# A's rows fetched by indirect DMA, W's table on the middle partitions, W and B loaded through ScalarE's queue

### Which function is being tuned?

```python
# x [128, 64, 1024], A [8, 1024, 16], B [8, 16, 1024], W [16, 64, 64], all float32
B_sel, A_sel = B[adapter_ids], A[adapter_ids]
Bx = einsum('bni,bri->bnr', x, B_sel)
x = x + einsum('bnr,bor->bno', Bx, A_sel)          # low rank, scaling 1
x = x + einsum('bct,bcd->bdt', x, W[mix_ids])      # mix of the 64 rows
```

### What does the change do?

A's table is no longer held in SBUF. VectorE works out, from the ids spread over all partitions, the row of DRAM that each partition of `a_sel` needs, and GpSimd issues one indirect DMA for each quad (128 rows of 2 KB); from the second quad on it first waits for the x of that quad's first pair. W's table lies on partitions 32 to 95, and `pick_w` works in parts of 32 partitions, four operations for a pair where there were two. W and B are loaded through ScalarE's queue; the x of pair 0 comes in two halves with a semaphore each. `pick_w` calls are moved ahead of copies, `sum_bx(2)` stands behind `add_low_rank(0)`, half of a later `sum_bx` stands behind `add_low_rank`, and four filler matmuls stand between the first turns and the first `mix`.

```diff
--- before.py
+++ after.py
@@ -19,7 +19,7 @@
 ROWS = P // QUAD
 
 
-IDLE = 31
+IDLE = (31, 4)
 
 
 TURNED = 8
@@ -41,8 +41,7 @@
     quadrant = [slice(j * ROWS, (j + 1) * ROWS) for j in range(QUAD)]
 
 
-    PART = BANK // 2
-    a_home = [(quadrant[0], slice(0, PART)), (quadrant[2], slice(PART, BANK))]
+    w_home = slice(ROWS, ROWS + C)
 
     with ExitStack() as ctx:
         def sb(name, shape, dt=F32):
@@ -59,9 +58,13 @@
         parity = sb("parity", [P, H])
         ids_raw = sb("ids_raw", [1, 2, batches], I32)
         ids = sb("ids", [1, 2, batches], I32)
-        a_table = sb("a_table", [P, adapters, PART])
+        spread_raw = sb("spread_raw", [P, batches], I32)
+        spread = sb("spread", [P, batches], I32)
+        place_raw = sb("place_raw", [P, 1], I32)
+        place = sb("place", [P, 1])
+        a_row_of = sb("a_row_of", [P, quads], I32)
         b_table = sb("b_table", [P, adapters, K, R])
-        w_table = sb("w_table", [C, mixes, C])
+        w_table = sb("w_table", [P, mixes, C])
         idle_rows = sb("idle_rows", [P, P], mybir.dt.bfloat16)
         unread = sb("unread", [1, 1])
 
@@ -90,10 +93,15 @@
         fold_ready = sem("fold_ready")
         parity_ready = sem("parity_ready")
         idle_ready = sem("idle_ready")
-        a_loaded, b_loaded, w_loaded = sem("a_loaded"), sem("b_loaded"), sem("w_loaded")
+        b_loaded, w_loaded = sem("b_loaded"), sem("w_loaded")
+        spread_loaded, spread_ready = sem("spread_loaded"), sem("spread_ready")
+        place_counted, place_ready = sem("place_counted"), sem("place_ready")
+        a_rows_known = sem("a_rows_known")
+        a_fetched = [sem(f"a_fetched{q}") for q in range(quads)]
+        x_first = [sem(f"x_first{h}") for h in range(H)]
         x_loaded = [sem(f"x_loaded{p}") for p in range(pairs)]
         xt_loaded = [sem(f"xt_loaded{p}") for p in range(turned_pairs, pairs)]
-        a_picked, b_picked, w_picked = sem("a_picked"), sem("b_picked"), sem("w_picked")
+        b_picked, w_picked = sem("b_picked"), sem("w_picked")
         xt_turned = [sem(f"xt_turned{h}") for h in range(H)]
         xt_copied = [sem(f"xt_copied{h}") for h in range(H)]
         bx_summed = sem("bx_summed")
@@ -131,13 +139,11 @@
                 sp.dma_start(x_t_direct[:, p - turned_pairs].rearrange("t (h n) c -> t h n c", h=H), x_turned[:, at]
                              ).then_inc(xt_loaded[p - turned_pairs], 16)
 
-            load(0)
-            sp.dma_start(w_table[:], w_rows).then_inc(w_loaded, 16)
-            sp.dma_start(b_table[:], b_cols).then_inc(b_loaded, 16)
+            for h in range(H):
+                cols = slice(h * BANK, (h + 1) * BANK)
+                sp.dma_start(x_pair[:, 0, cols], x[0:PAIR, :, cols].rearrange("b c t -> (b c) t")
+                             ).then_inc(x_first[h], 16)
             load(1)
-            for home, cols in a_home:
-                sp.dma_start(a_table[home], a_rows[:, :, :, cols].rearrange("r h a t -> (r h) a t")
-                             ).then_inc(a_loaded, 16)
             for p in range(2, pairs):
                 if p >= turned_pairs:
                     load_turned(p)
@@ -160,21 +166,23 @@
             for kind, top in enumerate((adapters, mixes)):
                 nc.gpsimd.tensor_scalar(ids[:, kind, :], ids_raw[:, kind, :], 0, top - 1,
                                         ALU.max, ALU.min).then_inc(ids_ready, 1)
-            pool.wait_ge(ids_ready, 2)
-            adapter_of = loaded_ids(pool, 0, adapters)
-
-            pool.wait_ge(a_loaded, 16 * len(a_home))
+            nc.gpsimd.iota(place_raw[:], [[0, 1]], base=0, channel_multiplier=adapters).then_inc(place_counted, 1)
+
+
+            pool.wait_ge(a_rows_known, QUAD)
             for q in range(quads):
-                for j in range(QUAD):
-                    for home, cols in a_home:
-                        last = nc.gpsimd.tensor_copy(
-                            a_sel[quadrant[j], q, cols].rearrange("k (n t) -> k n t", n=1),
-                            a_table[home, bass.ds(adapter_of[QUAD * q + j], 1), :])
-                last.then_inc(a_picked, 1)
+                if q >= 1:
+                    pool.wait_ge(x_loaded[PAIR * q], 16)
+                nc.gpsimd.indirect_dma_start(
+                    a_sel[:, q, :], None, a_rows.rearrange("r h a t -> (r h a) t"),
+                    bass.IndirectOffsetOnAxis(ap=a_row_of[:, q:q + 1], axis=0)).then_inc(a_fetched[q], 16)
 
         @block.scalar
         def _(act):
             act.dma_start(ids_raw[:], ids_rows).then_inc(ids_loaded, 16)
+            act.dma_start(spread_raw[:], ids_rows[:, 0, :].to_broadcast([P, batches])).then_inc(spread_loaded, 16)
+            act.dma_start(w_table[w_home], w_rows).then_inc(w_loaded, 16)
+            act.dma_start(b_table[:], b_cols).then_inc(b_loaded, 16)
             act.wait_ge(idle_ready, 1)
             nc.scalar.copy(unread[:], idle_rows[0:1, 0:1])
 
@@ -237,11 +245,27 @@
             def pick_w(p):
 
                 for b in range(PAIR):
-                    last = nc.vector.tensor_tensor(
-                        w_mix[rows_of[b], p, :].rearrange("q (n d) -> q n d", n=1),
-                        w_table[:, bass.ds(mix_of[PAIR * p + b], 1), :],
-                        identity[0:C, 0:C].rearrange("q (n d) -> q n d", n=1), ALU.add)
+                    for part in range(C // ROWS):
+                        last = nc.vector.tensor_tensor(
+                            w_mix[quadrant[PAIR * b + part], p, :].rearrange("q (n d) -> q n d", n=1),
+                            w_table[quadrant[1 + part], bass.ds(mix_of[PAIR * p + b], 1), :],
+                            identity[quadrant[1 + part], w_home].rearrange("q (n d) -> q n d", n=1), ALU.add)
                 last.then_inc(w_picked, 1)
+
+            def find_a_rows():
+
+                dve.wait_ge(place_counted, 1)
+                nc.vector.tensor_copy(place[:], place_raw[:]).then_inc(place_ready, 1)
+                dve.wait_ge(spread_loaded, 16)
+                nc.vector.tensor_scalar(spread[:], spread_raw[:], 0, adapters - 1, ALU.max, ALU.min
+                                        ).then_inc(spread_ready, 1)
+                dve.wait_ge(place_ready, 1)
+                dve.wait_ge(spread_ready, 1)
+                for j in range(QUAD):
+                    nc.vector.tensor_scalar(a_row_of[quadrant[j]],
+                                            spread[quadrant[j]].rearrange("q (n j) -> q j n", j=QUAD)[:, j, :],
+                                            place[quadrant[j]], -j * ROWS * adapters, ALU.add, ALU.add
+                                            ).then_inc(a_rows_known, 1)
 
             def copy_xt(p):
 
@@ -268,18 +292,20 @@
                 dve.wait_ge(out_summed, q + 1)
                 nc.vector.tensor_copy(y[:, QUAD * q + j, :], ps_out[:, j, :]).then_inc(y_by_dve, 1)
 
-            copy_xt(0)
+            find_a_rows()
             dve.wait_ge(w_loaded, 16)
             pick_w(0)
+            copy_xt(0)
             pick_w(1)
+            pick_w(2)
             copy_xt(1)
-            pick_w(2)
             pick_w(3)
             copy_bxt(0)
             copy_bx(0)
             copy_xt(2)
             dve.wait_ge(parity_ready, 1)
             copy_v(0)
+            pick_w(4)
             copy_y(0, 1)
             copy_y(0, 3)
             copy_xt(3)
@@ -290,8 +316,9 @@
                 copy_bx(q)
                 copy_v(q)
                 if q + 1 < quads:
-                    pick_w(PAIR * (q + 1))
-                    pick_w(PAIR * (q + 1) + 1)
+                    pick_w(PAIR * q + 3)
+                if q + 2 < quads:
+                    pick_w(PAIR * q + 4)
                 copy_y(q, 1)
             copy_y(quads - 1, 3)
 
@@ -299,7 +326,7 @@
         def _(pe):
             def turn_x(p, h):
 
-                pe.wait_ge(x_loaded[p], 16)
+                pe.wait_ge(x_loaded[p] if p else x_first[h], 16)
                 if p >= 1:
                     pe.wait_ge(xt_copied[h], p)
                 for n in range(KH):
@@ -308,14 +335,15 @@
                                                identity[:])
                 last.then_inc(xt_turned[h], 1)
 
-            def sum_bx(p):
-
-                if p >= turned_pairs:
-                    pe.wait_ge(xt_loaded[p - turned_pairs], 16)
-                pe.wait_ge(b_picked, p + 1)
-                if p % PAIR == 0 and p >= PAIR:
-                    pe.wait_ge(bxt_copied, p // PAIR)
-                for k in range(K):
+            def sum_bx(p, chunks=range(K)):
+
+                if chunks[0] == 0:
+                    if p >= turned_pairs:
+                        pe.wait_ge(xt_loaded[p - turned_pairs], 16)
+                    pe.wait_ge(b_picked, p + 1)
+                    if p % PAIR == 0 and p >= PAIR:
+                        pe.wait_ge(bxt_copied, p // PAIR)
+                for k in chunks:
                     if p < turned_pairs and k % KH == 0:
```

(24 more changed lines are left out.)

### Where does the old version spend its time?

One profiled execution on the slowest core, in us unless ns is written; L12 is line 12 of the kernel. 1 busy time (PEld: TensorE's weight loads), 2 busy tenths in 40 slices (PEclk: granted clock), 3 DMA queues, 4 the chain that ended last, 5 costly groups with the idle time before them and its releaser, 6 DMA issues.

```text
span 46.0 us, 1034 instructions; the slowest of 8 cores (43.8 to 46.0 us)
## 1 busy us (share of the span) xinstructions
PE 31.2 (68%) x367; PEld 16.3 (35%) x367; DVE 17.0 (37%) x44; ACT 11.5 (25%) x30; POOL 13.8 (30%) x40
## 2 busy tenths in 40 slices
PE   1998039359999959995599994999969964000000
PEld 1996039020592647631333632336324220000000
DVE  0600000560006956329522599425592224600000
ACT  0930003540009170637700017000170004400000
POOL 3240000000006989889889883000000000000000
PEclk9999999999999999999999999999999999975555
DMA  0199999899999999699999999999954998269960
GB/s 0 25 264 335 157 196 388 291 192 233 189 264 410 406 410 314 125 214 267 388 392 371 340 395 399 394 322 328 264 192 103 182 290 294 80 144 212 274 257 25
DMA packets 4808, 11.87 MB, mean 258 GB/s; under 512 B 514, under 2 KB 1026, under 8 KB 4802
## 3 DMA queue, kind: packets, MB, share of 16 engines
q1 hardware_dynamic: 3648, 9.70, 72.3%
q10 hardware_dynamic: 1154, 2.10, 14.7%
HBM read 7.60 MB, written 4.19 MB: 256 GB/s over the span
## 4 chain that ended last, share of the span: by engine, by line
PE 52%; DVE 13%; DMA 12%; issue 3%; ACT 2%; DVEq 2%
PE ps_out L359 18%; DMA x_pair<-x 12%; PE ps_out L368 10%; PE ps_xt L307 10%; PE ps_bx L324 7%; DVE y L269 6%; PE ps_sv L336 5%; DVE w_mix L240 4%; ACT y L196 2%; PE ps_sv L345 2%; DVE x_t L249 2%; DVEq L47 1%; DVE bx_t L254 1%; DVEq L240 1%; DVE v L263 1%
## 5 line engine op out<-in xcount | busy, mean ns | idle before, releaser
L170 POOL COPY a_sel<-a_table 32x256 f32 x32 | 12.6, 393 | 12.1 <-DMA a_table<-a_rows 10.7
L359 PE MATMUL ps_out<-x_pair,w_mix 64*64 64x512 f32 x64 | 9.6, 672 | 2.2 <-DVE w_mix L240 1.2
L196 ACT COPY y<-ps_out 128x512 f32<-128x512 f32 x8 | 4.3, 589 | 14.2 <-PE ps_out L368 14.2
L307 PE MATMUL ps_xt<-identity,x_pair 128*128 128x128 f32 x32 | 6.0, 334 | 2.1 <-DMA x_pair<-x 2.1
L269 DVE COPY y<-ps_out 128x512 f32<-128x512 f32 x8 | 5.3, 686 | 3.5 <-PE ps_out L368 3.4
L249 DVE COPY x_t<-ps_xt 128x512 f32<-128x512 f32 x4 | 2.8, 688 | 10.4 <-PE ps_xt L307 10.4
L307 PEld LDWEIGHTS ps_xt<-identity,x_pair 128*128 128x128 f32 x32 | 4.6, 175 | 3.8 <-issue 3.7
L191 ACT COPY x_t<-ps_xt 128x512 f32<-128x512 f32 x4 | 2.3, 586 | 11.6 <-PE ps_xt L307 11.6
L240 DVE TENSOR_TENSOR w_mix<-w_table,identity 64x64 f32<-64x64 f32 x16 | 4.8, 298 | 0.2
L368 PE MATMUL ps_out<-a_sel,v 32*64 32x512 f32 x64 | 4.5, 613 | 0.4 <-DVE v L263 0.4
L375 PE MATMUL ps_bx<-idle_rows 128*128 128x128 bf16 x31 | 3.5, 310 | 1.0 <-DVE idle_rows L227 1.0
(11 more groups left out here) (16 smaller groups left out, 8.4 us busy)
## 6 DMA issues: line engine op xcount, KB each, us to landing
x_pair<-x SPq DMA_DIRECT2D x8, 512.0 KB, 12.1
x_t_direct<-x_turned SPq DMA_DIRECT2D x4, 512.0 KB, 17.1
out<-y SPq DMA_DIRECT2D x8, 256.0 KB, 5.3
out<-y ACTq DMA_DIRECT2D x8, 256.0 KB, 5.5
b_table<-b_cols SPq DMA_DIRECT2D x1, 512.0 KB, 6.9
a_table<-a_rows SPq DMA_DIRECT2D x2, 256.0 KB, 9.7
w_table<-w_rows SPq DMA_DIRECT2D x1, 256.0 KB, 6.5
ids_raw<-ids_rows ACTq DMA_DIRECT2D x1, 0.1 KB
```

The costliest lines, as they stand in the source:

```text
L170: last = nc.gpsimd.tensor_copy(a_sel[quadrant[j], q, cols].rearrange("k (n t) -> k n t", n=1), a_table[home, bass.ds(adapter_of[QUAD * q + ...
L196: nc.scalar.copy(y[:, QUAD * q + j, :], ps_out[:, j, :]).then_inc(y_by_act, 1)
L307: last = nc.tensor.transpose(ps_xt[:, h, n * P:(n + 1) * P], x_pair[:, p, k * P:(k + 1) * P], identity[:])
L359: nc.tensor.matmul(ps_out[rows_of[h], PAIR * i + b, :], w_mix[rows_of[b], p, :], x_pair[rows_of[b], p, h * BANK:(h + 1) * BANK], start=Tru ...
```

### What were the times without the change?

| what | us |
|---|---|
| time, median of 3 runs | 48.5 (47.78 to 48.53) |
| the profiled execution: its time | 47.87 |
| its span on the slowest core | 46.0 (cores 43.8 to 46.0) |
| TensorE busy | 31.2 (68%) |
| VectorE / ScalarE / GpSimd busy | 17.0 / 11.5 / 13.8 |
| chain that ended last: TensorE, VectorE, DMA | 52%, 13%, 12% |
| moved by DMA | 11.87 MB, 258 GB/s over the span |

### What was expected?

The prediction took TensorE to bound the kernel from the first x-W product to the last product with A, before an unshortened 7.4 us tail; 0.8 + 0.6 + 0.6 + 0.55 + 0.5 - 0.4 = 2.65 us, from 48.5 to 45.8 us, range 44.0 to 47.6.

### Did it help?

The edit cost 10.1% of the run time.

The changed kernel takes 52.58 us (median of 4 runs, 52.33 to 53.13), the kernel before 48.14 us in the same comparison (47.61 to 48.53). The ratio is 1.101, with a 95% interval of 1.083 to 1.119: 10% slower. The profiled execution took 52.33 us, its slowest core 50.5 us (cores 45.9 to 50.5).

What follows compares the result with a forecast made beforehand.

Steps and rivals of the forecast that it cites:

- The start becomes 0.8 us shorter, W having a queue of its own: Before the first W product: sums first, W in its own queue and x in halves start it 0.8 us earlier.
- W still has to land: Start: a limit named beside the earlier first W product, along with sums split in two; no size of its own.
- Four fillers close the gap before the first W product: Start: four filler matmuls close the gap before the first W product, saving 0.6 of 0.89 us of slow running.
- The middle becomes 1.15 us shorter up to the second quad: Middle: fewer sums before the fold's copy, 0.6 us less; pair 2's sum behind the first A product, about 0.55 us less.
- Half a sum moved into the wait for the copy of y: Middle: half a sum fills the 0.61 us wait for the copy of y; about 0.5 us less for two quads.
- Eight more VectorE operations per quad stay mostly hidden: Middle: VectorE's added operations, eight per quad, mostly cost no time; no term in the sum.
- Early products meet loads not yet landed: Middle: with DMA engines busy and A fetched as 1 MB, earlier products may meet unlanded loads; 0.4 us given back.
- The strongest way to the slower side: GpSimd's row fetches land late or stretch loads and stores; TensorE waits 3.5 us more, 49.4 us; slower by over 2%: 0.05.

### Why was the prediction wrong?

The main cause: **moved to ScalarE's queue, W and B landed 2.9 and 4.4 us later (means over the cores: W at 9.9 us instead of 7.0, B at 13.1 us instead of 8.7), and all products but the first turns of x wait for them.** Done alone on the kernel before, that move took it from 48.20 to 50.79 us (single executions: 47.07 and 47.36 against 50.55 us), made B land 3.8 us later and lengthened the mean span by 2.9 us, where the whole change costs 3.5 us. With the move undone, the changed kernel's first product with A comes 4.2 us earlier, but its time falls only to 51.45 us, because a second limit, the late rows of A, then takes over (point 5). With both the move and the fetches' wait for x undone it took 48.94 and 49.49 us, against 48.05 to 48.58 us of the kernel before.

How it works is seen in the trace. SyncE's queue had x of pairs 1 to 3 lined up by 3 us. In the old order W and B stood ahead of x of pair 1 and were in after 1.75 MB had been moved (158 GB/s for 6 us, 295 GB/s to 8.7 us). In the new one the x of pairs 1 and 2, 1.0 MB, had landed by 13.2 us when B, issued at 2.4 us, had not. A second queue added no bandwidth: in the first 12 us the kernel before moved 207 GB/s on average over the cores, and 206 GB/s with W and B on ScalarE's queue. It only gave up the order.

The loads came in almost always in the order in which they were issued, over both queues together. In the changed kernel SyncE issues x of pair 1 at 1.65 us and of pair 2 at 2.12 us, ScalarE W at 1.71 us and B at 2.36 us; on the slowest core they landed at 9.1 (x), 11.0 (W), 13.2 (x) and 14.5 us (B). On six of the eight cores x of pair 1 landed ahead of W. With W and B moved on the kernel before, x of pair 1 (issued at 1.19 us) landed ahead of W (1.3 us) on all eight cores. Without the spread load of the ids, where W was issued at 1.3 us and x of pair 1 at 1.65 us, W landed first on all eight. No kernel has ScalarE issue W and B ahead of all x, so whether the second queue by itself costs anything stays open.

The Trainium skill, DMA: Bandwidth & Descriptors, section Queues, rings and completion order, says that each DMA engine takes turns between the queues it has work for, a packet at a time. From 6 us on the trace agrees in direction: from 6 to 14.5 us SyncE's queue moved 1.57 MB and ScalarE's 0.79 MB on the slowest core of the changed kernel. Before 6 us it does not: with only W and B moved, ScalarE's queue moved at most 0.10 MB of W by then on any core, and SyncE's 0.90 to 1.05 MB of x. The Trainium skill, DMA: Bandwidth & Descriptors, section Issuing engines are not separate DMA queues, has it that DMAs of several issuing engines run on the same 16 and interleave. The 207 and 206 GB/s above agree with the first half of this.

Point by point:

1. *The start becomes 0.8 us shorter, W having a queue of its own.* This is the step that failed. "A queue of its own" was read as "lands sooner", with "W still has to land" as an aside, and B's landing was left out of the sum. W landed 2.9 us later instead, and B 4.4 us. The first W product came 2.4 us later on the slowest core and the first product with B 3.5 us later. With the tables on SyncE's queue and no spread load of the ids, the first W product came at 7.8 us on average, where it came at 8.0 us before the change, and the first product with B at 9.8 us in both: even then 0.2 us at most and not 0.8.
2. *Four fillers close the gap before the first W product, 0.6 us of slow running saved.* Wrong by the same step. They took 0.55 us and a gap of 5.1 us followed. The granted clock fell to 0.50 (1.2 GHz), and on the slowest core pair 1 was turned in 1.97 us (1.49 before), mixed in 1.99 us (1.09) and multiplied by B in 0.86 us (0.64). That is 1.6 us more of slow running, part of the 4.9 us by which the kernel is behind there. No kernel was run without the fillers; with the tables on SyncE's queue and no spread load a gap of 0.5 to 3.1 us still followed them.
3. *The middle becomes 1.15 us shorter up to the second quad, for less of VectorE ahead of the fold and for a sum moved behind the first product with A.* Right in mechanism, mis-sized, at 0.5 us. From the product with B of pair 1 to the first product with A it is 3.62 us where it was 4.15 us; from there to the second quad's first W product it is 3.52 us in both. The product with B of pair 1 was still running slow (0.22 us), and a new wait of 0.26 us for v arose, because the moved sum no longer covers the copy of x that stands ahead of v on VectorE. The wait of 1.10 us that the moved sum was to fill shrank to 0.66 us.
4. *Half a sum moved into the wait for the copy of y is worth 0.5 us over two quads.* It brought nothing: 14.6 us from the second quad's first W product to the last product with A before, 14.8 us after. The wait that was to be filled stayed, 0.78 us where it was 0.61 us. TensorE reached its product with A 0.1 us sooner after each quad's start, not 0.25 us, for it then waited for v. Split in two, the sums of W take 1.84 us for two pairs on VectorE (1.66 us before) and stand ahead of the copy of y; from the second quad's product with A to the next W product it is 2.69 us where it was 2.30 us. What TensorE won, VectorE took. "Eight more VectorE operations per quad stay mostly hidden" was wrong for this quad, and there are four more, not eight.
5. *Early products meet loads not yet landed, 0.4 us given back.* Not met in the changed kernel, which is too late for it: TensorE waits for no load after B. But it is the reason why undoing the queue does not pay. With both the queue undone and the spread load gone, the kernel took 50.44 us: the first product with A comes 1.4 us earlier than before the change, and the last one 1.1 us later. Of these 2.5 us given back, 2.3 us (mean over the cores) are waits for A's rows. The last quad's fetch of A waits for the x of pair 6, is issued between 27.5 and 30.1 us and lands 7 to 9 us later. With the tables on SyncE's queue and the fetches issued early that wait is gone and waits of up to 2.6 us for turned x take its place, at a DMA share of 1.06 and 0.98.
6. *The strongest way to the slower side was GpSimd's fetches, for which TensorE would wait 3.5 us.* Not what made this kernel slow: TensorE waits for no row of A in it, and taking the fetches' wait for x away alone left it at 51.84 us. It is the limit behind the first one, though: with the tables back on SyncE's queue seven of eight cores wait for A's rows, 0.9 to 4.0 us. The forecast named neither the queue nor the spread load of the ids as a danger. The latter is a second cause: without it the mean span fell from 48.6 to 47.6 us.

What stays open, besides the second queue by itself: how far the fetches' extra half megabyte, apart from their place in time, costs anything. No kernel was run with A's table back and the rest of the change kept, and none with the tables back, no spread load and early fetches together.

### What carries over to other kernels?

In this kernel, with its DMA engines full, loads landed almost always in the order of their issue: a small table that everything waits for belongs ahead of the bulk loads, and moving it to a second queue, where it was issued behind them, made it 2 to 4 us later. When work is pulled forward, look for each load that is triggered by an earlier landing, and ask whether it still comes in time; here it did not, by up to 4 us. And count the operations of every engine that stands between two products: what TensorE saved in this kernel, VectorE's split sums took.

### What did the hardware show that was not expected?

- The load that spreads the ids over 128 partitions is 8 KB and took 5.8 us from issue to landing. While it was under way the core's DMA engines stood mostly idle, although 0.5 MB and more were lined up in both queues: share 0.27 and 70 GB/s from 3.5 to 6 us, against 0.98 and 226 GB/s on the slowest core of the kernel without it. With the load kept and W and B on SyncE's queue the share was 0.32 to 0.78, where it was 0.27 to 0.52 with them behind it on ScalarE's. Why one small load holds up the other queue too, no run here shows.
- An indirect fetch of 128 rows of 2 KB takes GpSimd 0.95 us, but lands only 5.9 to 9.3 us after its issue on the slowest core, with the DMA engines full (share 0.85 to 1.01 from 6 to 36 us), and up to 13.2 us after it on one core of the kernel with the tables back and early fetches. Here it would have to be issued 9 us and more ahead.
- Loads through two queues almost always landed in the order of their issue over both: with W and B moved on the kernel before, x of pairs 0 and 1, then W, on all eight cores, although W was issued only 0.1 us behind x of pair 1 and through the other queue. In the changed kernel W landed 0.6 and 1.3 us ahead of the x of pair 1 on two cores, and with early fetches it was ahead on four, where it was issued up to 0.1 us behind it.
